# GpSimd adds softmax exponentials over chunks before TensorE sums them over partitions

**Profile.** One profiled execution on the slowest core, in us unless ns is written; L12 is line 12 of the kernel. 1 busy time (PEld: TensorE's weight loads), 2 busy tenths in 40 slices (PEclk: granted clock), 3 DMA queues, 4 the chain that ended last, 5 costly groups with the idle time before them and its releaser, 6 DMA issues.

```text
span 2182.0 us, 33266 instructions
## 1 busy us (share of the span) xinstructions
PE 1778.5 (82%) x11448; PEld 996.3 (46%) x11448; DVE 1448.3 (66%) x2546; ACT 999.6 (46%) x1483; POOL 525.6 (24%) x279
## 2 busy tenths in 40 slices
PE   3899898689999795777776767766576999999997
PEld 1566565456666541333433434333333444444443
DVE  2666665146565433999999999999334777777662
ACT  2556555156666532444444444444224544445430
POOL 3000040000000001666565656666101000000000
PEclk9999998589999896767778778787587999999997
DMA  3010140000000003010100100100000000000000
GB/s 94 30 44 37 48 104 29 0 15 30 15 28 0 2 0 79 29 30 5 34 7 27 33 4 30 33 4 16 0 1 14 14 15 15 14 14 14 0 1 5
DMA packets 18011, 49.84 MB, mean 23 GB/s; under 512 B 2709, under 2 KB 9926, under 8 KB 17912
## 3 DMA queue, kind: packets, MB, share of 16 engines
q1 hardware_dynamic: 14568, 41.21, 5.8%
q0 software_dynamic: 3344, 7.41, 1.3%
HBM read 42.24 MB, written 6.37 MB: 22 GB/s over the span
## 4 chain that ended last, share of the span: by engine, by line
PE 59%; issue 15%; DVE 15%; DMA 4%; ACT 4%; POOL 2%; DVEq 1%; SPq 0%; ACTq 0%; POOLq 0%
PE TR L736 8%; PE PS L835 7%; PE PS L720 6%; DVE m L1982 4%; PE PO L754 4%; PE PM L863 4%; DVE VV L1986 4%; DMA CT<-ctx_transposed 4%; PE PO L863 4%; PE PS L688 2%; PE PS L867 2%; PE PS L1009 2%; PE PS L1209 2%; PE PM L1197 2%; PE PS L683 2%
## 5 line engine op out<-in xcount | busy, mean ns | idle before, releaser
L1982 DVE MAX8 m<-VV 128x8 f32<-128x750 f32 x336 | 303.9, 932 | 13.6
L599 POOL TENSOR_SCALAR ST<-ST,limit 128x1500 f32<-128x1500 f32 x56 | 227.8, 4068 | 259.5 <-DVE limit L2026 232.0
L1009 PE MATMUL PS<-KTT,QP 128*128 128x500 f32 x336 | 235.5, 858 | 46.1 <-DVE nb L2009 45.1
L736 PE MATMUL TR<-ident,ST 112*125 112x112 f32 x1536 | 222.2, 281 | 1.6 <-issue 0.8
L736 PEld LDWEIGHTS TR<-ident,ST 112*125 112x125 f32 x1536 | 193.8, 191 | 60.9 <-issue 59.1
L1335 ACT ACTIVATE ST<-TR 125x448 f32<-125x448 f32 x256 | 138.8, 543 | 152.8 <-PE TR L736 152.8
L1986 DVE MATCH_REPLACE8 VV<-m,VV 128x750 f32<-128x750 f32 x224 | 206.1, 924 | 0.0
L1326 ACT ACTIVATE ST<-ST,least_r 112x1500 f32<-112x1500 f32 x128 | 196.7, 1537 | 9.4 <-DVE least_r L1690 9.3
L603 POOL TENSOR_TENSOR ST<-ST 128x1500 f32<-128x1500 f32 x56 | 188.3, 3362 | 16.1 <-POOL ST L599 16.1
L1035 PE MATMUL PO<-ST,VV 125*27 125x128 f32 (+1 forms) x1344 | 93.6, 340 | 120.7 <-ACT ST L1522 118.2
L1395 ACT ACTIVATE ST<-PS 125x448 f32<-125x448 f32 (+1 forms) x208 | 112.8, 544 | 155.7 <-PE PS L835 155.7
(11 more groups left out here) (324 smaller groups left out, 2792.4 us busy)
## 6 DMA issues: line engine op xcount, KB each, us to landing
NAT<-in_ctx SPq DMA_DIRECT2D x20, 750.0 KB
CT<-ctx_transposed SPq DMA_DIRECT2D x12, 750.0 KB, 10.5
ctx_transposed<-CT SPq DMA_DIRECT2D x8, 750.0 KB, 3.3
big<-in_L_ffn_W POOLq DMA_DIRECT2D x2, 2048.0 KB, 12.7
ST<-in_ctx SPq DMA_DIRECT2D x4, 750.0 KB
ST<-ctx_transposed SPq DMA_DIRECT2D x4, 750.0 KB, 4.2
big<-in_L_ffn_We POOLq DMA_DIRECT2D x2, 1024.0 KB, 13.6
ST<-in_L_xattn_Wkv SPq DMA_DIRECT2D x8, 128.0 KB, 2.6
```

The lines of the kernel that those rows point to most:

```text
L599: pool.tensor_scalar(P[:, k % 2, :], SC[:, k % 2, :], limit[:, k % 2:k % 2 + 1], None, ALU.is_ge).then_inc(S("reached"), 1)
L736: mm = pe.transpose(TR[0:CK, (k + r) % 2, m * PAIR:(m + 1) * PAIR], RP[0:PAIR, k % RING, c * CK:(c + 1) * CK], ident[0:PAIR, 0:PAIR])
L1009: mm = pe.matmul(PS[:, n, 0:500], QP[:, par, 128 * j:128 * j + 128], KTT[:, par, n * 500:(n + 1) * 500], start=True, stop=True)
L1982: return mark(dve.max(into[:, 8 * r:8 * r + 8], of))
```

**Old kernel.**

| What | Value |
|---|---|
| median time | 2188.17 us |
| the profiled execution: its own time, its span | 2183.78 us, 2182.0 us |
| TensorE, VectorE, ScalarE, GpSimd busy over the span | 82%, 66%, 46%, 24% |
| 1700 to 2000 us (inside the last attention layer), TensorE | no idle time, granted clock 1.00 |
| same stretch, VectorE, ScalarE | 73 to 77%, 49 to 50% busy |
| same stretch, GpSimd | 4.1 to 6.0 us busy in each 100 us |
| running maximum L1841 in this layer, duration of one: min, median, max | 1077, 1092, 2471 ns |
| values copy of GpSimd L644, min, median, max | 1460, 1462, 2162 ns |

**Reference program.**

```python
xn   = _layernorm(ctx, ln1_w, ln1_b)
latn = _layernorm(layernorm(x), ln2_w, ln2_b)
k, v = split(concatenate([xn, latn], axis=1) @ Wkv)      # 1556 keys a batch
weight = softmax((q * scale) @ (k * scale).T)            # over the 1556 keys
out = (weight @ v) @ Wo                                  # per batch and head
```

**Modification.** GpSimd adds the twelve full chunks of exponentials into three tiles `EA` (3 x 448 columns, in the idle buffer `CT`), with three additions of 125 x 1344. TensorE then makes four sums over partitions, one in each column group: three of `EA` and one of the 56-row chunk. GpSimd starts a unit's additions once the sums of the unit before are made (`summed3`); ScalarE overwrites a buffer of exponentials only once they are added (`added3`). The copy of the values is now issued between the additions of two units.

```diff
@@ -272,6 +272,7 @@
         DG = sb("DG", [PAIR, 4, PAIR])
         pick = sb("pick", [128, 128])
         RB = XNT[:, :]
+        EA = CT[0:CK, 0:3 * UNIT].rearrange("p (c n) -> p c n", c=3)
         SB = SUB[:, 2, :]
         O3 = QB[:, :, 0:NQ]
         pm = sb("pm", [PAIR, 2])
@@ -636,6 +637,9 @@
                 pool.tensor_copy(KTT[:, par, NK:NK3], LT[:, bass.ds(b * NQ, NQ)]).then_inc(S("v3_ready"), 1)
                 pool.tensor_copy(QP[:, par, :].rearrange("p (h q) -> p h q", q=NQ),
                                  Q3[:, :, bass.ds(b * NQ, NQ)]).then_inc(S("v3_ready"), 1)
+
+            def values(b, par):
+
                 if not isinstance(b, int):
                     stand(pool, S("weighed3"), 2 * b - 2 + WEIGHED)
                 pool.tensor_copy(V3[0:NQ, par, CH, :], LN_[:, bass.ds(b, 1), :].rearrange("p a d -> p (a d)"))\
@@ -643,11 +647,32 @@
                 stand(pool, S("values_made3"), b + 1)
                 pool.tensor_copy(V3[0:CK, par, 0:CH, :], NAT[:, :, :]).then_inc(S("v3_ready"), 1)
 
-            keys_queries(0, 0)
-            keys_queries(1, 1)
+            def add_exponentials(u, up):
+
+                if not (isinstance(u, int) and u == 0):
+                    stand(pool, S("summed3"), u)
+                stand(pool, S("exp_made3"), 3 * u + 2)
+                pool.tensor_tensor(EA, SU[0:CK, up, 0:3, :], SU[0:CK, up, 3:6, :], ALU.add).then_inc(S("part_added3"), 1)
+                stand(pool, S("exp_made3"), 3 * u + 3)
+                stand(pool, S("part_added3"), 2 * u + 1)
+                pool.tensor_tensor(EA, EA, SU[0:CK, up, 6:9, :], ALU.add).then_inc(S("part_added3"), 1)
+                stand(pool, S("part_added3"), 2 * u + 2)
+                pool.tensor_tensor(EA, EA, SU[0:CK, up, 9:12, :], ALU.add).then_inc(S("added3"), 1)
+
+            for b in range(2):
+                keys_queries(b, b)
+                values(b, b)
+            add_exponentials(0, 0)
+            add_exponentials(1, 1)
             with pool.Fori(1, NB // 2) as i:
                 for par in range(2):
-                    keys_queries(2 * i + par, par)
+                    b = 2 * i + par
+                    keys_queries(b, par)
+                    add_exponentials(2 * b - 2, 0)
+                    values(b, par)
+                    add_exponentials(2 * b - 1, 1)
+            for u in (UNITS - 2, UNITS - 1):
+                add_exponentials(u, u % 2)
 
 
         @block.tensor
@@ -855,19 +880,24 @@
                     o = (PO, PM)[up]
                     if p == 0:
                         pe.wait_ge(S("v3_ready"), 4 * b + 4 + PRIME)
-                        stand(pe, S("sums_out3"), u + PRIME)
                         stand(pe, out_made, u - 1 + 2 * PRIME)
                     pe.wait_ge(S("exp_made3"), 3 * u + p + 1)
                     cs = [4 * p, 4 * p + 1, 4 * p + 2, 4 * p + 3] + ([CH] if p == 2 else [])
                     for c in cs:
-                        pe.matmul(o[:, 0:UNIT], V3[0:size(c), par, c, :], SU[0:size(c), up, c, :],
-                                  start=(c == 0), stop=(c == chunks - 1))
-                    for c in cs:
-                        at = QUAD * (c % 4)
-                        mm = pe.matmul(PS[at:at + 1, 3, 0:UNIT], ones[0:size(c), 0:1], SU[0:size(c), up, c, :],
-                                       start=(c < 4), stop=(c == CH or 9 <= c < CH))
+                        mm = pe.matmul(o[:, 0:UNIT], V3[0:size(c), par, c, :], SU[0:size(c), up, c, :],
+                                       start=(c == 0), stop=(c == chunks - 1))
                     if p == 2:
                         mm.then_inc(S("weighed3"), 1)
+                        sums(u, up)
+
+                def sums(u, up):
+
+                    pe.wait_ge(S("sums_out3"), u + PRIME)
+                    stand(pe, S("added3"), u + 1)
+                    for m, e in enumerate([SU[0:NQ, up, CH, :]] + [EA[:, c, :] for c in range(3)]):
+                        mm = pe.matmul(PS[QUAD * m:QUAD * m + 1, 3, 0:UNIT], ones[0:NQ if m == 0 else CK, 0:1], e,
+                                       start=True, stop=True)
+                    mm.then_inc(S("summed3"), 1)
 
                 def sums_spread(u):
 
@@ -1412,7 +1442,7 @@
 
                     def sums_out():
 
-                        act.wait_ge(S("weighed3"), u + WEIGHED)
+                        act.wait_ge(S("summed3"), u)
                         if not (isinstance(u, int) and u == 1):
                             act.wait_ge(S("sums_spread3"), u - 1)
                         act.activation(SB, PS[:, 3, 0:UNIT], ACT.Copy).then_inc(S("sums_out3"), 1)
@@ -1425,6 +1455,8 @@
                             if not last:
                                 copy_out(ring, c, (s + 1) % 2)
 
+                    if not first and not last:
+                        act.wait_ge(S("added3"), u)
                     copies(range(4))
                     exps(u, s % 2, 0)
                     exps(u, s % 2, 1)
```

**Outcome.** New time over old: 1.0383, so slower.

The kernel became slower: 2274.44 us, median of 4 runs (2271.12 to 2277.32), against 2190.44 us before, median of 4 (the 2188.17 us further up is the median of three of them). The ratio is 1.0383, with a 95% interval of 1.035 to 1.0416. The profiled execution has a span of 2275.6 us.

A forecast was written before the change was run, and what follows sets the result against it. VectorE was to set the pace in the last attention layer: plus 6 us in one kind of unit and plus 3 us in the other, 72 us in all, cut to two thirds, plus 47 us, giving 2235 us, range 2165 to 2275.

The forecast's parts named there:

- The direction: Whole kernel: slower by over 0.5%, chance 0.71; within 0.5%, chance 0.10.
- main cause: Last attention layer: VectorE operations with both inputs in SBUF stand still during GpSimd's three additions, about 9 us a unit.
- The discount of a third: Last attention layer: some additions fall beside PSUM reads or between VectorE's waits, so two thirds of 72 us count, 47 us.
- what VectorE had to spare: Unit shown, last attention layer: the last maximum ends 3.1 us before needed, leaving plus 6 us of about 9 us delay.
- The relief: TensorE's sums, last attention layer: one round replaces three stretches, saving 2.6 us a unit net, 41 us over sixteen units.
- the faster case: Last attention layer: VectorE barely held, slack covers the rest, TensorE's 41 us come through, 2147 us; faster by over 0.5%: 0.19.

**Why the prediction was right, and which of its steps missed.**

The forecast was slower, 2235 us with a range of 2165 to 2275 us. The measured 2274.44 us lies 0.56 us below the upper end of that range, so it is luck that the size still fitted: the rise was 84 us and not 47 us. The direction and its main cause were not luck.

In what follows, a slot is the time from one turn of the maxima on TensorE to the next, in the last attention layer. Even slots took 27.8 us before the change and odd ones 30.0 us. The 15 slots of the layer took 423.6 us before and 516.4 us after, 92.8 us more, in one profiled execution of each kernel, whose spans differ by 93.6 us.

**The main cause was forecast, and the runs show it.** While GpSimd adds tiles in SBUF, VectorE's operations with two SBUF inputs stand still. With the three additions taken out and everything else of the change left in, the kernel took 2149.1 us, 1.5% less than before the change (ratio 0.9846). With two fills in place of each addition, which keep GpSimd as busy at the same place but read nothing, it took 2155.75 us (0.9856). The four running maxima of an even slot took 14.09 us beside the additions, 5.84 us without them (a copy of values by GpSimd, 1.46 us long, still fell among them) and 4.47 us beside the fills (where it came after them).

**The discount of a third was wrong.** The prediction took nine microseconds of delay a slot, subtracted what VectorE had to spare (6 us left in an even slot, 3 us in an odd one, 72 us in all), and then kept only two thirds, since some additions would fall beside operations that read PSUM. Hardly any did: in the odd slot looked at, one of 0.27 us. In an even slot the maxima were 8.25 us late, of which the 3.1 us to spare leave 5.2 us. In an odd slot the last two running maxima, the one of 56 rows and the joining one were held for 6.9 us (10.4 us against 3.4 us). VectorE's wait for copies ahead of them (5.0 us before, 4.0 us after) covered only the first 2 us of the first addition. From its subtraction to its last maximum VectorE took 30.7 us in an odd slot against 25.1 us, 5.6 us more, of which 1.8 us to spare leave 3.8 us. That is 4.5 us a slot on average, as the prediction had before its discount, and 66.1 us over the 15 slots.

**A term was missing: TensorE's clock.** Once TensorE waits 4.9 to 7.3 us a slot, its granted clock reads 0.50, the level of 1.2 GHz, in the work just after the wait shown (5.7 us long), and VectorE in turn waits for that work (38.0 us in total for the spread maxima, 16.6 us before). From the start of a turn to VectorE's subtraction of the maxima it took 75.6 us in the 15 slots, against 48.9 us before the change and 48.3 us with the additions taken out. So the clock is worth about 27 us, 1.8 us a slot. With surplus products filling most of the gap, that time fell by 18.2 us and the 15 slots by 17.5 us; slots that followed a filled gap were 2.5 us shorter. The Trainium skill, "TensorE: Matmul & The Clock Gate", section "What's actually happening", has the idle state at 1.2 GHz and the busy one at 2.4 GHz, and the trace agrees with its readings of 0.50 and 1.00.

**The relief was mis-sized.** It entered only the forecast of the faster case. There the prediction let one round of four column groups take 0.93 us, for 2.6 us a unit and 41 us in all. The round took 1.70 us, because the product with 56 rows does not run beside those with 125; with four operands of 125 rows it took 0.87 us. The relief was 2.0 us a slot, 30.5 us in 15 slots, when nothing held VectorE. With the additions in place, putting the old sums back cost only 7.0 us in the layer, since 19 us of the relief merely lengthened the wait. The Trainium skill, "TensorEngine Tiling (Array Packing)", section "Key Properties", says that changing the tiling mode drains TensorE, and its section "Available Configurations" lists configurations with 64-row tiles beside those with 128 rows. If 56 rows fall into the first and 125 into the second, the trace agrees.

**How the miss adds up.** The 92.8 us of the 15 slots are 66.1 us of VectorE's delay beyond what it had to spare, and 26.7 us from turn to subtraction. The prediction had 72 us for the first, cut to 47 us by its discount, and nothing for the second. Seen from TensorE, the same 92.8 us are 93.1 us of waiting for the last maximum and 30.2 us of longer work, less the relief of 30.5 us; 27.3 of the 30.2 us lie between turn and subtraction.

**What to carry to other kernels.**

Work moved to GpSimd that reads SBUF is free only while VectorE has nothing to do with two SBUF inputs: look at what VectorE runs at the moment the moved work will start, count the full duration of each GpSimd instruction as a stop, and ask how much of VectorE's idle time lies behind the stop rather than ahead of it. When a TensorE-bound stretch gets a gap like these (5.7 us), add the products after the gap at half speed if someone waits for them. And column groups with operands of 56 and of 125 rows did not run side by side here, while four of 125 rows did, so expect a short last chunk to pay for a round of its own.

**What the runs showed of the hardware.**

- GpSimd and VectorE took turns: an addition of 1344 columns took 3.02 us where it came first and 3.64 to 3.68 us where it had to wait for a maximum, and a maximum of 56 x 448 took 3.31 us instead of 0.62 us.
- An operation of VectorE with one input in PSUM took 0.27 us in the middle of an addition, and 0.28 us before the change.
- A fill of 125 x 1344 by GpSimd took 1.22 us, and four maxima beside six such fills took 4.47 us, 1.1 us each.
- After a gap of 5.7 us the clock read 0.50 over the next 4 us. After surplus products with 1.24 us left idle it read 1.00, and with 2.76 us left idle 0.58.
- A one-column product of 56 rows ran alone for 0.91 us ahead of three of 125 rows in other column groups; a fourth one of 125 rows in its place started with them.
